# Two mixture-of-experts layers: the experts' shares spread by DMA broadcasts instead of matrix products, with the start of the kernel rearranged

## The edit

The shares are transposed once as 32-bit numbers, copied by ScalarE to wT, stored to DRAM (w_dram), and read back by DMA, broadcast over the partitions, into a double buffer (wide): two experts of 64 partitions a half, so four DMAs a chunk, in the first mixture, one expert over 128 partitions, one DMA a chunk, in the second. GpSimd multiplies the squared hidden values by wide; ScalarE does ReLU and square; VectorE has only the router and the late gates. Weights have four slots in place of two, and TensorE runs the first layer two chunks ahead of the second. In the front, the small loads go to ScalarE's queue, VectorE's scans and GpSimd's additions have another order, the decay factors are one instruction, two copies move from VectorE to GpSimd, and features are projected k before q (ORDER). rw and bias now lie in the space of wz, so their loads wait for the gate projections of the last group of heads.

```diff
     def sync(sp):
         sp.dma_start(f[:, 0, :], a["fT"][0:P, :]).then_inc(f_in[0], 16)
-        sp.dma_start(wu[:], a["wu"]).then_inc(wu_in, 16)
-        sp.dma_start(cond, a["cond"].partition_broadcast(P)).then_inc(cond_in, 16)
...
         for c in range(CT):
             pool.wait_ge(exps_ready, 2 * c + 2)
             step(pool.tensor_tensor(eu[:, c, :], eu[:, c, :], fm[:, c, :], ALU.subtract))
-            step.issue(pool.tensor_tensor(ownv[:, c, :], eu[:, c, :], f[:, c, :], ALU.mult))
             pool.wait_ge(fwd_ready, 2 * c + 1)
             pool.tensor_tensor(df[:, c, :], df[:, c, :], eu[:, c, :], ALU.add).then_inc(own_added, 1)
+            step(pool.tensor_tensor(ownv[:, c, :], eu[:, c, :], f[:, c, :], ALU.mult))
+            if c == 1:
+                pool.wait_ge(r_ready, 1)
             pool.wait_ge(fwd_ready, 2 * c + 2)
-            step.need(step.n)
             pool.tensor_tensor(nf[:, c, :], nf[:, c, :], ownv[:, c, :], ALU.add).then_inc(own_added, 1)
...
+        pool.wait_ge(decay_in, 48)
+        pool.wait_ge(consts_in, 16)
+        rest.issue(pool.tensor_copy(mask[:], mask32))
+        rest.issue(pool.tensor_copy(identb[:], ident[:]))
+        for h in range(NH):
+            at = halves(h)
+            pool.wait_ge(sums_read, COLS_READ + h + 1)
+            rest(pool.tensor_copy(rows[:, at], grow[:, at]))
...
+        act.dma_start(wu[:], a["wu"]).then_inc(wu_in, 16)
+        act.dma_start(cond, a["cond"].partition_broadcast(P)).then_inc(cond_in, 16)
         act.preload_act_table_set("natural_log_exp_and_others")
...
-        for i in range(2):
-            for c in range(CT):
-                last = dve.tensor_scalar(fac[:, i, c, :], thalf, dw[:, i * CT + c:i * CT + c + 1], None, ALU.mult)
-        step(last)
+        step(dve.tensor_tensor(fac[:].rearrange("p i c b -> p (i c) b"), thalf.unsqueeze(1).to_broadcast([P, 2 * CT, B]),
+                               dw.unsqueeze(2).to_broadcast([P, 2 * CT, B]), ALU.mult))
 
         dve.wait_ge(exps_ready, 1)
         scan(0, df, ek, 1).then_inc(fwd_ready, 1)
+        dve.tensor_scalar(tout[:], tf, -0.2, -0.8, ALU.mult, ALU.add).then_inc(tout_ready, 1)
         step.issue(scan(0, db, ek, -1))
         step(dve.tensor_tensor(ekv[0], ek[0], f[:, 0, :], ALU.mult))
         scan(0, nf, ekv, 1).then_inc(fwd_ready, 1)
         step.issue(scan(0, nb, ekv, -1))
-        denominator(0)
         dve.wait_ge(exps_ready, 3)
         scan(1, df, ek, 1).then_inc(fwd_ready, 1)
         step.issue(scan(1, db, ek, -1))
+        step(dve.tensor_tensor(ekv[1], ek[1], f[:, 1, :], ALU.mult))
+        scan(1, nf, ekv, 1).then_inc(fwd_ready, 1)
+        denominator(0)
         numerator(0)
-        step(dve.tensor_tensor(ekv[1], ek[1], f[:, 1, :], ALU.mult))
         quotient(0)
-        scan(1, nf, ekv, 1).then_inc(fwd_ready, 1)
+        step.issue(scan(1, nb, ekv, -1))
         denominator(1)
-        step.issue(scan(1, nb, ekv, -1))
         numerator(1)
         quotient(1)
 
     def early(dve):
         dve.wait_ge(heads_in, 48)
-        dve.wait_ge(decay_in, 48)
-        dve.wait_ge(consts_in, 16)
-        dve.tensor_copy(mask[:], mask32)
-        dve.tensor_copy(identb[:], ident[:])
...
         pe.wait_ge(env["consts_in"], 16)
         pe.wait_ge(env["consts_set"], 3)
         pe.wait_ge(front["r_ready"], 1)
+        front["heads_full"](pe, 0)
         for n in range(4):
             half(0, n, 0)
-        front["heads_full"](pe, 0)
         pe.wait_ge(front["r_ready"], 2)
+        for n in range(2):
+            half(0, n, 1)
         front["heads_full"](pe, 1)
-        for n in range(4):
+        for n in range(2, 4):
             half(0, n, 1)
         project_qk(0, 4)
+        project_qk(0, 5)
+        project_qk(0, 6)
         front["sums"](pe)
-        project_qk(0, 5)
+        project_qk(0, 7)
+        k_norm(0, 0)
         pe.wait_ge(front["sums_read"], front["ROWS_READ"])
-        k_norm(0, 0)
...
+    UNITS, LEAD, SLOTS = 4, 2, 4
+    FIRST, NW = NS // 2, NM // 2
+    NC = FIRST + NW
+    SHARED = FIRST * UNITS
+    PER = NM * P // E
+    BLOCKS, ROWS = (2, P // PER) if PER < P else (1, 1)
+    WIDE = 16 * BLOCKS * ROWS
+    LOGITS = 3 if which == 0 else 7
+    TURNED = (2, 3) if which == 0 else (4, 5)
...
+    chunk = env["feat"][:].rearrange("p n x -> p (n x)").rearrange("p (s k n) -> p s k n", s=SLOTS, k=4)
+    small = env["wz"][:].rearrange("p c v n -> p (c v n)")
+    rw, bias = small[:, 0:CT * E].rearrange("p (c e) -> p c e", c=CT), small[:, CT * E:CT * E + E]
+    wide = sb("wide", [P, 2, BLOCKS, NT])
+    h2, hw = (sb(n, [P, 2, UNITS, HALF]) for n in ("relu2", "weighted"))
+    w_dram = nc.dram_tensor(name + "shares", (E, NT), F32).ap()
...
+        def follow(c, slot, more):
+
+            if not known(c) or c >= 2:
+                sp.wait_ge(weighted, (c - 1) * UNITS)
+            for t in range(BLOCKS):
+                for i in range(ROWS):
+                    part = slice(i * P // ROWS, (i + 1) * P // ROWS)
+                    sp.dma_start(wide[part, slot % 2, t, :],
+                                 w_dram[ds((c * BLOCKS + t) * ROWS + i, 1), :].rearrange("o n -> (o n)")
+                                 .partition_broadcast(P // ROWS)).then_inc(wide_in[slot % 2], 16)
+            if more:
+                sp.wait_ge(chunk_done, c - 1 + FIRST)
+                load(sp, c + 2 + FIRST, (slot + 2 + FIRST) % SLOTS)
...
+        sp.wait_ge(wT_ready, NH)
+        sp.dma_start(w_dram, wT[:]).then_inc(wT_out, 16)
+        sp.wait_ge(wT_out, 16)
+        for c in range(2):
+            follow(c, c, c + 2 + FIRST >= SLOTS)
+        with sp.Fori(0, (NW - 4) // 4) as k:
+            for j in range(2, 6):
+                follow(k * 4 + j, j, True)
+        for c in range(NW - 2, NW):
+            follow(c, c, False)
...
+    def gpsimd(pool):
+        def pair(k):
+
+            for j in range(2):
+                for u in range(UNITS):
+                    n = (k * 2 + j) * UNITS + u
+                    if u == 0:
+                        pool.wait_ge(wide_in[j], k * WIDE + WIDE)
+                        if not known(k) or 2 * k + j - 1 + FIRST >= 1:
+                            pool.wait_ge(chunk_done, k * 2 + j - 1 + FIRST)
+                    pool.wait_ge(square_done, SHARED + n + 1)
+                    pool.tensor_tensor(hw[:, j, u, :], h2[:, j, u, :], wide[:, j, u // NH % BLOCKS, halves(u % NH)],
+                                       ALU.mult).then_inc(weighted, 1)
+
+        pair(0)
+        with pool.Fori(1, NW // 2) as k:
+            pair(k)
...
+    def scalar(act, ahead_of=None):
+        def unit(n, j, u, to):
+
+            act.wait_ge(hidden_full, n + 1)
+            act.activation(h2[:, j, u, :], banks[u][:], ACT.Relu).then_inc(relu_done, 1)
+            act.wait_ge(relu_done, n + 1)
+            act.activation(to[:, j, u, :], h2[:, j, u, :], ACT.Square).then_inc(square_done, 1)
+
+        def units(c, j):
+            for u in range(UNITS):
+                unit(SHARED + c * UNITS + u, j, u, h2)
...
+        for h in range(NH):
+            act.wait_ge(wT_full, h + 1)
+            act.activation(wT[:, halves(h)], banks[TURNED[h]][0:E, :], ACT.Copy).then_inc(wT_ready, 1)
+        units(1, 1)
         if late:
-            late["scalar"](act)
             ahead_of(act)
-        before = 4 if KB else 2
-
-        def eight(k, n):
-            for u in range(before, n):
-                unit(UNWEIGHTED + k * 8 + u, u % 4)
-                if late and u == 10:
-                    late["exp"](act, k + 1)
-
-        if late:
             late["exp"](act, 0)
...
-        step(dve.tensor_tensor(w[:], w[:], total[:].unsqueeze(2).to_broadcast([P, TT, E]), ALU.mult))
-
-        step(dve.tensor_copy(part[:, 0, :, :], w[:]))
-        step(dve.tensor_tensor(rest[:], w[:], part[:, 0, :, :], ALU.subtract))
-        step(dve.tensor_copy(part[:, 1, :, :], rest[:]))
...
+        dve.tensor_tensor(w[:], w[:], total[:].unsqueeze(2).to_broadcast([P, TT, E]), ALU.mult).then_inc(w_ready, 1)
 
         if late:
             late["vector"](dve)
-        with dve.Fori(0, NC // 2) as k:
-            for u in range(8):
-                unit(UNWEIGHTED + k * 8 + u, u % 4)
-                if late:
+            with dve.Fori(0, CT * B) as k:
...
-        if not (isinstance(n, int) and n < 2):
-            pe.wait_ge(relu_done, n - 1)
+        if not known(n) or n >= UNITS:
+            pe.wait_ge(relu_done, n - 3)
         t, h = u // 2, u % 2
         for c in range(CT):
-            last = pe.matmul(banks[h][:], chunk[:, slot, c, t * P:(t + 1) * P], rT[:, c, halves(h)],
+            last = pe.matmul(banks[u][:], chunk[:, slot, c, t * P:(t + 1) * P], rT[:, c, halves(h)],
                              start=(c == 0), stop=(c == CT - 1))
...
+        def second(u, slot, of, start=False, stop=False):
+
...
+        def turn(four, j, ahead=True, opens=False, ends=False):
+
+            c = four * SLOTS + j
+            if ahead:
```

(165 more changed lines are left out.)

202 lines of the change are left out of this document (44 added, 158 removed).

## What the kernel has to compute

```python
decay = exp(-exp(w)) * (0.5 + 0.5 * sigmoid(sum(time_emb)))
# a = a * decay + ekv_t ; b = b * decay + ek_t, forwards (nf, df) and backwards (nb, db)
base = sigmoid(r) * (num / max(den, 1e-8))
out = base * (0.8 + 0.2 * tf)
...
# first mixture: relu2(x) = relu(x) ** 2
w_dense = zeros((T, E)).at[arange(T)[:, None], top_idx].add(topw)
h = relu2(einsum('th,eih->tei', x, w1))
h = h * w_dense[:, :, None]
routed = einsum('tei,ehi->th', h, w2)
shared = relu2(x @ shared_up.T) @ shared_down.T
out = routed + shared
...
# second mixture: w_tok holds the softmax of the two chosen logits
h = square(relu(einsum('nc,ecd->ned', x_flat, w_fc)))
y = einsum('ned,edc->nec', h, w_proj)
out = einsum('nec,ne->nc', y, w_tok)
```

## The kernel as it stood

| what | before |
|---|---|
| device time, median of 3 (lowest to highest) | 1559.2 us (1557.64 to 1559.8) |
| profiled execution: its time, its span | 1557.71 us, 1555.9 us |
| mean granted TensorE clock | 0.979 |

### Profiler output for the unedited kernel

How to read it: one execution, slowest core, us unless ns; L and a number is a source line. 1 busy time by engine, 2 the same in 40 slices (tenths; PEclk the granted TensorE clock), 3 DMA queues, 4 the chain that set the end, 5 groups by cost and what they waited for, 6 DMA issues and landing times.

```text
span 1555.9 us, 23543 instructions
## 1 busy us (share of the span) xinstructions
PE 1448.4 (93%) x8504; PEld 815.3 (52%) x8504; DVE 1156.8 (74%) x2603; ACT 783.0 (50%) x1637; POOL 379.8 (24%) x339
## 2 busy tenths in 40 slices
PE   0687999999999999999999999999799999998999
PEld 0353765665575575575475575484344444344333
DVE  8879798888888888888888988954787887713112
ACT  4357576677667667766766766753212112211111
POOL 4030150140141132123114104034233333101222
PEclk9889999999999999999999999989899999998999
DMA  3000010000000000000001000002211101000011
GB/s 101 0 15 27 16 48 1 16 21 28 15 21 28 16 21 28 15 21 28 15 15 35 15 1 21 1 20 93 101 34 50 48 31 46 29 0 1 29 42 41
DMA packets 17730, 44.12 MB, mean 28 GB/s; under 512 B 3906, under 2 KB 9178, under 8 KB 16474
## 3 DMA queue, kind: packets, MB, share of 16 engines
q1 hardware_dynamic: 16154, 40.11, 7.7%
q10 hardware_dynamic: 1472, 2.62, 0.5%
HBM read 40.63 MB, written 2.10 MB: 27 GB/s over the span
## 4 chain that ended last, share of the span: by engine, by line
PE 80%; DVE 12%; ACT 4%; issue 2%; POOL 1%; DMA 0%; DVEq 0%; SPq 0%; ACTq 0%; POOLq 0%
PE bank L481 13%; PE bank L1785 11%; PE bank L1749 10%; PE bank L518 7%; PE bank L559 6%; PE bank L1889 4%; PE bank L596 4%; DVE conv L1046 3%; PE bank L611 3%; PE bank L528 3%; PE bank L510 2%; PE bank L591 2%; ACT z L872 2%; PE bank L503 2%; PE bank L602 2%; PE bank L613 2%
## 5 line engine op out<-in xcount | busy, mean ns | idle before, releaser
L1046 DVE SCALAR_TENSOR_TENSOR conv<-bank,taps,conv 128x510 f32<-128x510 f32 (+2 forms) x384 | 283.9, 743 | 35.7 <-ACT conv L803 25.9
L481 PE MATMUL bank<-rT,wf 128*128 128x512 f32 x512 | 259.8, 624 | 45.1 <-DVE rT L240 45.0
L1614 ACT ACTIVATE ffn_relu<-bank 128x512 f32<-128x512 f32 x100 | 59.7, 597 | 311.2 <-PE bank L1749 311.2
L1785 PE MATMUL bank<-ffn_weighted,feat 128*128 128x512 f32 x400 | 195.3, 612 | 1.8 <-DVE ffn_weighted L1727 1.8
L1749 PE MATMUL bank<-rT,feat 128*128 128x512 f32 x400 | 187.6, 593 | 0.0
L1727 DVE TENSOR_TENSOR ffn_weighted<-ffn_relu,bank 128x512 f32<-128x512 f32 x96 | 65.8, 687 | 146.7 <-POOL ffn_relu L1585 131.1
L1585 POOL TENSOR_TENSOR ffn_relu<-ffn_relu 128x512 f32<-128x512 f32 x96 | 107.3, 1118 | 254.7 <-ACT ffn_relu L1614 254.7
L481 PEld LDWEIGHTS bank<-rT,wf 128*128 128x128 f32 x512 | 92.1, 196 | 127.6 <-issue 122.3
L1279 POOL TENSOR_TENSOR sq<-sq,qsq 128x512 f32<-128x512 f32 x64 | 83.0, 1297 | 277.8 <-ACT sq L982 276.4
L1749 PEld LDWEIGHTS bank<-rT,feat 128*128 128x128 f32 x400 | 75.6, 190 | 93.8 <-issue 93.8
L518 PE MATMUL bank<-zs,wo 128*128 128x512 f32 x256 | 120.8, 603 | 0.0
(11 more groups left out here) (269 smaller groups left out, 2751.5 us busy)
## 6 DMA issues: line engine op xcount, KB each, us to landing
feat<-in_L_chunks_dram SPq DMA_DIRECT2D x25, 512.0 KB
wf<-in_wf_dram SPq DMA_DIRECT2D x8, 1024.0 KB, 4.9
wz<-in_wz_dram SPq DMA_DIRECT2D x8, 512.0 KB, 3.2
wo<-in_wo_dram SPq DMA_DIRECT2D x8, 512.0 KB, 3.3
feat<-in_L_spread_dram SPq DMA_DIRECT2D x33, 40.0 KB
m<-in_fT_dram SPq DMA_DIRECT2D x2, 512.0 KB, 5.1
xT<-in_xT_dram SPq DMA_DIRECT2D x1, 1024.0 KB, 8.9
slice<-in_fT_dram SPq DMA_DIRECT2D x8, 128.0 KB, 3.0
```

The lines of the kernel that those rows point to most:

```text
L481: ins = pe.matmul(banks[bank_of(p, n)][:], wf[:, c, n // NH, :], rT[:, c, halves(n % NH)], start=(c == 0), stop=(c == CT - 1))
L1046: dve.scalar_tensor_tensor(acc[:, :, k:], src[:, :, 0:T - k], taps[:, n // NH, KS - 1 - k:KS - k], acc[:, :, k:], ALU.mult, ALU.add).then_inc(
L1785: last = pe.matmul(banks[4 + 2 * c + h][:], chunk[:, slot, CT + t, c * P:(c + 1) * P], hw[:, u, :], start=start, stop=stop, skip_group_che ...
```

## On the chip

The kernel now needs 3.9% less time.

The kernel took 1498.68 us (1496.33 to 1499.12) against 1559.5 us: a ratio of 0.9609, 95% interval 0.9592 to 0.9625.

The account below looks back on a forecast made before the run. The prediction took TensorE to bound both mixtures. Its terms, 14 + 15 for spreading products, 6 + 4 for the mixtures' stalls and 8 for the front, made 47 us off 1559: 1512 us, range 1500 to 1528.

Parts of the forecast that it names:

- the front's term: Front, ahead of the mixtures: 8 us off, 6 us from rT coming sooner and 2 us more in the first group.
- the first group of heads: First group's opening, behind rT: 2 us more off, beside the 6 us for an earlier rT.
- waits for GpSimd: Front: dropping VectorE's waits for GpSimd and ordering the scans should bring rT forward by some 6 us.
- the spreading products: Both mixtures: 96 products leave TensorE's chain, 64 x 0.22 = 14 us and about 30 x 0.51 = 15 us.
- the 24-row product lengthened its follower: Second mixture: the second-layer product behind each spreading product takes 1.91 us, not 1.72; the 0.19 us should go too.
- what is left of the stalls: First mixture: 4 us of stall left at its opening, some 4 us at its end; gain about 6 us.
- broadcasts as the bound: Mixtures: 1 MB broadcasts take 17 us a chunk against TensorE's 13.8, so TensorE waits; about 1590 us, slower 0.04.

## Afterwards

### Why the forecast had the direction right and the size too small

- **The main cause.** The kernel's time fell by 61 us, from 1559.5 to 1498.68 us, because two separate gains add up: the new front alone took 27.6 us off (1532.7 us) and the new mixtures alone 34.7 us (1525.59 us). The forecast had 8 and 39 us. That the total came out only 1.3 us below the forecast's range (1500 to 1528 us) is in part luck: the mixtures gave 4 us less than forecast, the front almost 20 us more.
- **The step that failed: the front's term.** The forecast read that VectorE is busy 51.9 of the first 60 us and gave the front 8 us: 6 for an earlier rT (the front's output, which TensorE waits for), 2 for the first group of heads. It did name waits for GpSimd among what would go, but its 6 us are less than the 8.1 us in which VectorE was not busy; waits inside the busy time were not priced. Measured by stage the front gave 25.9 us. With the old scan stage put back into the new kernel it took 1512.43 us (13.8 us lost); with TensorE's old order in the first group put back, 1513.21 us (14.5 us lost). Together that is 28.3 us, the front's 27.6 us within the spread of the runs.
- **First half of the miss: busy time that was waiting.** In the scan stage before, two 4-element operations of VectorE took 2.32 and 2.17 us, a sum of two operands 3.38 and two tensor_scalars 2.71 and 2.72 us, each beside a GpSimd operation; after, the same five took 0.16, 0.25, 1.20, 0.69 and 0.69 us. That is 10.3 of the 11.8 us by which rT came sooner. Holding GpSimd back by one added wait in the old kernel shortened the first two to about 0.16 us and the kernel to 1554.94 us (ratio 0.9971, 0.9958 to 0.9984), which a length of VectorE's own cannot do. GpSimd's old order alone, put back into the new kernel, brought one tensor_scalar back from 0.69 to 2.71 us and rT 1.9 us later; for the sum of two operands the rows alone speak. The scans, which read one operand from PSUM, took 2.40 us for four beside GpSimd and 2.42 us without it. The Trainium skill (SBUF — State Buffer, Who interferes with whom) says that a VectorE instruction in a two-port mode, which tensor_scalar can enter, contends with GpSimd, and one with two SBUF inputs with a GpSimd instruction that reads SBUF, and that whichever comes first holds the shared ports for its whole length; these rows agree, with 2.32, 2.71 and 3.38 us against 0.16, 0.69 and 1.20 us.
- **Second half of the miss: an order that made one engine's wait another's.** Before, TensorE did the sums of decays and waited for their rows (4.42 us idle) ahead of projections that VectorE's convolutions needed, and VectorE stood idle for 7.41 us in front of the last of them. With just that order put back into the new kernel it took 1510.77 us (12.1 us lost): TensorE was idle for 3.83 and 2.53 us, its granted clock over the 28 us behind rT was 0.74 for 1.00 (a mix of the 1.2 and 2.4 GHz levels), and VectorE was idle for 6.32 and 7.32 us where the new kernel has 1.00 us. The forecast gave the first group 2 us and named no wait of TensorE there.
- **A theory of mine that fell.** The new order of features, k ahead of q, was not the cause: undone, it cost 3.1 us by the times (1501.78 us, intervals overlap) and 2.4 us by the trace.
- **Right: the spreading products.** They cost 0.22 us each in the first mixture, and 0.32 us plus 0.19 us on the product behind in the second; a unit now takes 3.43 us in both. The 64 and 32 of them make 14 and 16 us, most of the 16.9 and 19.7 us that the two mixtures gained by stage. That the 24-row product lengthened its follower was a guess that held: padded to 120 rows in the old kernel, the pair took 0.22 and 1.72 us and the kernel 1551.46 us.
- **Right in kind, too small in size: what is left of the stalls.** The forecast left 4 us of stall at the first mixture's opening and 4 at its end; TensorE is idle 6.0 and 6.5 us there. The mixer behind lost 1.9 us at a granted clock of 0.97, which was not forecast. Putting ScalarE's exponential of the late gates one chunk sooner removed the end's wait and the mixer's loss (1491.7 us). The opening's wait stayed: 1 MB of broadcasts takes 6.9 us from first issue to last landing, and issuing it sooner did not land it sooner.
- **Rightly dismissed: broadcasts as the bound.** With all broadcasts done twice TensorE still stayed busy for 150 of 150 us in mid-mixture, at a DMA share of 0.88, where the single broadcasts have 0.44 in the same stretch. So they leave room for one more copy; a third would need a share of 1.32 by the same step (three times 0.44), an estimate that no run tried.

What stays open is why the broadcasts that were issued sooner landed no sooner; nothing here separates the DMA engines' rate from the memory behind them.

### What to carry to other kernels

A busy share is not work: look for one operation that takes several times the length of its like, and see whether a GpSimd operation lies beside it, before calling an engine full. When two engines wait for each other in a chain of small steps, put the products that the pacing engine needs ahead of those that wait on it. When a stage is freed of its bound, look at its end: the side work that used to hide there (a gate slice behind an exponential) may now be the last to finish.

### What the runs showed of the hardware that was not expected

- A 24-row bfloat16 product of 512 columns took 0.32 us and made the 32-bit products behind it take 1.91 instead of 1.72 us; with 120 rows, 96 of them zeros, 0.22 and 1.72 us.
- Adding a wait on GpSimd made a kernel 4.6 us faster (1554.94 us): VectorE's operations on four elements had each stood for 2.2 to 2.3 us beside a GpSimd operation, and took about 0.16 us without one.
- The block goes both ways: GpSimd's operation took 3.24 us instead of 2.34 us where a VectorE sum of two operands had started just ahead of it (at 46.99 us, GpSimd's at 47.15 us).
- Twice the bytes of broadcast (2 MB in eight DMAs for 1 MB in four) took 15.0 us from first issue to last landing instead of 6.9 us.
